# Second dense attention: unread products in the tiles without weighted sums, and the projections, turns and values moved there

## The chip, the cores and the metric

The kernel runs on one core of a Trainium2 chip. The core has TensorE (matrix products; the profile calls it PE), VectorE (DVE), ScalarE (ACT), GpSimd (POOL) and a queue for DMAs that SyncE (SP) issues. The engines run side by side, each works through its own instructions in order, and they wait for one another by semaphores. The metric is the device time of one execution, in microseconds, lower is better.

## What is computed

The program is a model of four layers over 4 x 1024 tokens of width 128. The part that matters here is the attention of the second layer: 16 heads of width 8, four batches, with a gate on the weights in place of a softmax.

```python
q = _split_heads(x @ Wq.T + bq)
k = _split_heads(x @ Wk.T + bk)
v = _split_heads(x @ Wv.T + bv)
scores = jnp.einsum('bhqd,bhkd->bhqk', q, k) / scale
scores = jax.nn.sigmoid(scores - mu) * jnp.exp(scores)
scores = scores / jnp.sum(scores, axis=-1, keepdims=True)
out = jnp.einsum('bhqk,bhkd->bhqd', scores, v)
...
return out @ Wo.T + bo
```

## The kernel before, in words

`attention()` serves both the first layer (`first` true) and the second (`first` false); the change concerns the second. Its heads are taken in 32 pairs, p = 0 to 31, eight for each batch (b = p // 8, i = p % 8). A pair has 2 heads x 2 halves of the queries x 8 blocks of 128 keys, 32 score products of 128 x 512 (line 506). They are made twice: once for the exponential and once for the sigmoid, in two halves of the pair's time (`ps` 0 and 1). Which of the two functions comes first alternates with p, so ScalarE loads a table once a pair, ahead of the second half.

Each half has 11 tiles of three products (the last has two); through a pair they are counted by `at`, 0 to 21. For a tile TensorE makes its scores into one of two sets of three PSUM banks (0 to 2, 3 to 5). ScalarE applies the function to the whole tile (line 671). In the first half it writes into P, 32 blocks of weights. In the second it writes into one of three gate buffers (SGM), and VectorE multiplies the block of P by it (line 822); ScalarE may write a gate buffer again when the multiplication three tiles before is done. TensorE's weighted sums (`pv`, line 591: P times the values, four products for each block of keys, each recorded as two) follow every second tile: blocks 0 to 2 after tiles 16, 18 and 20, blocks 3 to 7 after tiles 0, 2, 4, 6 and 8 of the next pair. Tiles 9 to 15 have none. Bank 6 collects the sums. VectorE copies them out (`evac`, line 829), TensorE transposes the copy (`divide`, line 599) and VectorE divides by the sum of the weights (lines 834 and 840).

Everything else on TensorE in this attention uses bank 7 alone, the ring MISC: `divide`; the next batch's projections `qk` (line 519; VectorE adds the bias, line 749; GpSimd's `split`, lines 924 to 927, cuts the result in three bf16 parts, and SP sends them to DRAM, line 948, from where `fetch` brings a batch's rows back, line 971); its values `v` (line 528, VectorE line 805); its normalised rows, scaled by `xa` (VectorE, line 787) and turned by `xt` (TensorE line 536, VectorE line 793); and for the batch before, `turn` (line 608, VectorE's copy line 850) and `proj` (line 615, VectorE's residual add line 859). `take()` keeps for each bank which event ends its last use: whoever takes the bank next waits for that event first.

`order()` yields all steps in one order, and every engine walks through it and does its own part, so a step's place in it is its place in every engine's queue. A step that comes right after a tile of the second half stands on VectorE behind that tile's multiplication, on TensorE behind that tile's scores and ahead of the next tile's. Before the change the steps beside the tiles come from `spread(p, k)` and `norms(p, k)` at the ends of groups k = 0 to 7 (three tiles, for k = 3 and 7 two): projections in pairs i = 1 at k = 2, 5, 7 and i = 2 at k = 2, values in i = 5 at k = 5 and 7, turns and projections of the output in i = 0 at k = 4 to 7, `divide` at k = 3.

Of the kernel before, what the change touches and what calls it, by code (L numbers as in the profile page):

```python
# [15 lines left out]
NB = 4  # L16
# [128 lines left out]
def program(nc, a, out):  # L145
    ctx = ExitStack()
    with ctx:
# [22 lines left out]
        def take(e, bank, key, *until):  # L170
            return core.banks.take(e, bank, key, *until)
# [124 lines left out]
        def attention(first, rows, held, wq, wk, wv, bq, bk, bvb, wo, extra, load, row, gb=None, nested=None):  # L296
# [4 lines left out]
            with ExitStack() as c:  # L301
# [72 lines left out]
                def norms(p, k):  # L374

                    b = {0: 1, 7: 2, 15: 3}.get(p)
                    if p == 0 and k == 0:
                        yield "scales", 3, 1
                        yield "xn", 2
                        yield "xn", 3  # L380
                    if b and k in (1, 4):
                        yield "xa", 2 * b + k // 4
                    if b and k in (2, 5):
                        yield "xt", 2 * b + k // 4
                    if 2 <= p < 6 and k == 6:
                        yield "xn", p + 2
                    if p == 6 and k == 6:
                        yield "bias",

                def order():  # L390

                    for p in range(NP):
                        for k in range(8):
                            if nested:
                                for item in nested.opening(8 * (p - 30) + k):
                                    yield "second", *item
                            if p % 4 == 0 and k == (4 if first else 0) and p // 4 + 1 < NU:
                                yield "fetch", p // 4 + 1
                            if first:
                                if k == 1 and p:  # L400
                                    yield "evac", p - 1
                                yield "step", p, k
                                if k or p:
                                    yield ("pv", p, k - 1) if k else ("pv", p - 1, 7)
                                if k == 0 and 2 <= p + 1 < NP:
                                    yield "parts", p + 1
                                if k == 3 and p + 1 < NP:
                                    yield "send", p + 1
                            else:
                                for ti in range(2 if k % 4 == 3 else 3):  # L410
                                    yield "tile", p, k // 4, 3 * (k % 4) + ti
                                    at = 11 * (k // 4) + 3 * (k % 4) + ti
                                    if at > 15 and at % 2 == 0:
                                        yield "pv", p, (at - 16) // 2
                                    if p and at < 9 and at % 2 == 0:
                                        yield "pv", p - 1, 3 + at // 2
                                if k == 2 and p:
                                    yield "evac", p - 1
                            if k == 3 and p:
                                yield "divide", p - 1  # L420
                            if mix and p and k % 2 == 0 and 4 * (p - 1) + k // 2 < NC + 4:
                                yield "row", 4 * (p - 1) + k // 2
                            yield from spread(p, k)
                            if not first:
                                yield from norms(p, k)
                    if not first:
                        for kb in range(3, 7):
                            yield "pv", NP - 1, kb
                    yield "pv", NP - 1, 7
                    yield "evac", NP - 1  # L430
                    yield "divide", NP - 1
                    for what in ("turn", "proj"):
                        for j in range(2):
                            yield what, NB - 1, j
                    if nested:
                        for item in nested.opening(16):
                            yield "second", *item

                def spread(p, k):

                    b, i = p // 8, p % 8
                    if i == 0 and b and k >= 4:
                        yield ("turn", "proj")[k % 2], b - 1, (k - 4) // 2
                    if b + 1 < NB and i in (1, 2, 3) and k in (2, 5, 7):
                        f = 3 * (i - 1) + (2, 5, 7).index(k)
                        if f < 4 * NX:
                            q = f // NX
                            yield "qk", b + 1, q // 2, q % 2, f % NX
                            if f % NX == NX - 1:
                                yield "split", b + 1, q // 2, q % 2  # L450
                    if b + 1 < NB and i == 5 and k in (5, 7):
                        yield "v", b + 1, (k - 5) // 2

                def gated(p, ps):

# [31 lines left out]
                def pe_steps(e, ring, early, base):  # L487
                    n = 0
# [21 lines left out]
                    def one(what, *i):  # L510
                        nonlocal n, ring
                        if what == "qk":
                            b, qi, hf, x = i
# [48 lines left out]
                        elif what == "tile":  # L562
# [10 lines left out]
                                last = score(bk + x, p, y // 4, y % 2, y // 2 % 2, KG if gated(p, ps) else KS)  # L573
                            last.then_inc(*SC.up((what, *i)))
                            SC.at["unit", p // 4] = SC.n
                        elif what == "pv":
                            p, kb = i
                            e.wait_ge(DV, ("v", p // 8, 1))
                            e.wait_ge(DV, "zeroed")
                            if first:  # L580
                                e.wait_ge(PW, (p, kb, 1, 1))
                            else:
                                e.wait_ge(DG, (p, (4 * kb + 3) // 3))
                            if kb == 0:
                                take(e, PVB, ("pv", p), (AC if first else DV, ("os", p)))
                            for side in range(2):
                                for hf in range(2):
                                    gq = 32 * (2 * side + hf)
                                    x = 2 * hf + side
                                    src = P[(8 * p + kb) % 4][:, x, :] if first else P[:, 4 * kb + x, :]  # L590
                                    t = e.op.matmul(PS[gq:gq + 9, PVB, :], Vx[p // 8 % 2][:, kb, 8 * side + p % 8, :],  # L591
                                                    src, start=kb == 0, stop=kb == 7)
                            t.then_inc(*PV.up((p, kb)))
                        elif what == "divide":
                            p, = i
                            bm = take(e, ring.next(), ("divide", p), (DV, ("att", p)))
                            e.wait_ge(AC if first else DV, ("os", p))
                            for k in range(4):
                                t = e.op.transpose(PS[:, bm, k * 128:(k + 1) * 128], OS[:, k * 128:(k + 1) * 128],
                                                   ident[:])  # L600
                            t.then_inc(*PM.up(("divide", p)))
                        elif what == "turn":
                            b, j = i
                            bm = take(e, (ends if b == NB - 1 else ring).next(), ("turn", b, j),
                                      (AC if first else DV, ("turn", b, j)))
                            e.wait_ge(DV, ("att", 8 * b + 7))
                            for k in range(4):
                                t = e.op.transpose(PS[:, bm, k * 128:(k + 1) * 128], ATT[:, 4 * j + k, :], ident[:])
                            t.then_inc(*PM.up(("turn", b, j)))
                        elif what == "proj":  # L610
                            b, j = i
                            bm = take(e, (ends if b == NB - 1 else ring).next(), ("proj", b, j), (DV, ("proj", b, j)))
                            e.wait_ge(AC if first else DV, ("turn", b, j))
                            for k in range(4):
                                t = e.op.matmul(PS[:, bm, k * 128:(k + 1) * 128], ATT_T[j][:, 128 * k:128 * k + 128],
                                                wo, start=True, stop=True)
                            t.then_inc(*PM.up(("proj", b, j)))
# [2742 lines left out]
```

## Time and profile before

| | |
|---|---|
| runs, device time | 3975.29, 3975.39, 3980.74 us; median 3975.39 |
| the profiled execution, its span | 3981.0 us |
| TensorE busy in the span | 83% |
| VectorE, ScalarE busy | 67%, 65% |
| the second attention, by its activations (line 671) | 1097.7 to 2152.1 us |

The profile is of one execution, and its own time is known by its span. The shares are means over stages with different limits; a stage's limit is read in a window of that stage.

### The profile page before, as it was taken

How to read it: one execution, taken by the hardware profiler on the slowest of the kernel's cores; microseconds unless marked ns; L12 is line 12 of the kernel's file. 1: busy time of each engine (PE TensorE's matmuls, PEld its weight loads, DVE VectorE, ACT ScalarE, POOL GpSimd, SP SyncE). 2: the span in 40 equal slices, each digit the busy share in tenths (PEclk: the TensorE clock that was granted, in tenths of full speed). 3: DMA queues.
4: the chain of work that ended last, by engine and by line, in shares of the span. 5: the costliest groups of instructions: out<-in, count | busy, mean ns of one | idle time of the engine just before them, and what ended most of it. 6: DMA issues, size and time to landing. Idle time of an engine off the chain costs nothing. (4 is left out here: it accounts for less than half of the span.)

```text
span 3981.0 us, 53292 instructions
## 1 busy us (share of the span) xinstructions
PE 3298.0 (83%) x19900; PEld 1452.0 (36%) x19900; DVE 2648.5 (67%) x4288; ACT 2568.8 (65%) x4226; POOL 1415.7 (36%) x1418
## 2 busy tenths in 40 slices
PE   7989899999877777777777898889888999677777
PEld 4665222222211111111111566456654466323334
DVE  5235899999666666566565776467766423478887
ACT  2212777778889989899896787378743323325554
POOL 0530782010120110010001897189820442408886
PEclk9999999999978888888888999899988999888877
DMA  4121231110111000010100111011102022380001
GB/s 137 40 70 46 56 52 33 22 30 18 34 33 16 17 16 17 20 28 1 16 1 16 28 37 34 19 29 37 37 25 66 25 61 51 62 103 0 1 19 25
DMA packets 139703, 137.32 MB, mean 34 GB/s; under 512 B 41864, under 2 KB 104372, under 8 KB 139444
## 3 DMA queue, kind: packets, MB, share of 16 engines
q1 hardware_dynamic: 130420, 115.94, 13.5%
q0 software_dynamic: 8192, 16.79, 1.8%
q8 instruction: 157, 2.57, 0.3%
q10 hardware_dynamic: 832, 1.18, 0.2%
q14 instruction: 102, 0.84, 0.1%
HBM read 64.90 MB, written 33.82 MB: 25 GB/s over the span
## 5 line engine op out<-in xcount | busy, mean ns | idle before, releaser
L506 PE MATMUL PS<-t 50*128 50x512 bf16 (+2 forms) x3072 | 782.3, 428 | 290.8 <-ACT t L671 242.9
L671 ACT ACTIVATE t<-PS 128x1536 f32<-128x1536 f32 (+1 forms) x704 | 931.6, 1439 | 79.8 <-PE PS L506 73.7
L822 DVE TENSOR_TENSOR t<-t 128x1536 f32<-128x1536 f32 (+1 forms) x352 | 577.6, 1709 | 112.9 <-ACT t L671 112.8
L729 DVE TENSOR_REDUCE t<-PS 128x1 f32<-128x1024 f32 x512 | 602.7, 1218 | 49.3 <-PE PS L498 42.6
L652 ACT ACTIVATE t<-PS 128x512 f32<-128x512 f32 x1024 | 529.5, 605 | 129.0 <-PE PS L506 128.3
L591 PE MATMUL PS<-t 128*9 128x512 f32 x4096 | 574.1, 635 | 3.8 <-DVE t L822 1.6
L506 PEld LDWEIGHTS PS<-t 50*128 50x128 bf16 (+2 forms) x3072 | 156.1, 97 | 1063.8 <-ACT t L671 693.7
L1976 POOL TENSOR_TENSOR t<-t 128x512 f32<-128x512 f32 x128 | 159.8, 1269 | 559.0 <-ACT t L1841 557.5
L498 PE MATMUL PS<-t 48*128 48x512 bf16 x1024 | 339.8, 388 | 8.4 <-DVE t L729 5.2
L1301 POOL DMA_INDIRECT scr<-t x128 | 126.5, 988 | 303.8 <-DVE t L1292 140.8
L924 POOL CAST t<-t 128x512 bf16<-128x512 f32 x32 | 34.7, 1085 | 463.9 <-DVE t L749 461.9
L1863 ACT ACTIVATE t<-PS,t 128x128 f32<-128x128 f32 x512 | 180.3, 379 | 11.6 <-DVE t L1937 11.3
L829 DVE COPY t<-PS 128x512 f32<-128x512 f32 x32 | 22.1, 692 | 235.6 <-PE PS L591 235.6
L2837 PE MATMUL PS<-t 128*128 128x512 f32 x192 | 140.3, 822 | 46.0 <-ACT t L2938 24.4
L1310 POOL DMA_INDIRECT t<-scr,t x128 | 126.4, 988 | 136.6 <-DMA scr<-t 102.4
L899 POOL TENSOR_SCALAR t<-t 128x16 f32<-128x16 f32 x32 | 8.2, 255 | 446.7 <-DVE t L729 446.7
L1420 PE MATMUL PS<-t 128*128 128x320 f32 x512 | 156.1, 455 | 1.6 <-DVE t L1467 0.9
L2995 POOL TENSOR_TENSOR t<-t 128x256 f32<-128x256 f32 x124 | 105.6, 852 | 142.9 <-ACT t L2975 135.5
L1446 ACT ACTIVATE t<-PS 128x640 f32<-128x640 f32 x64 | 45.1, 704 | 164.6 <-PE PS L1420 164.6
L1753 PE MATMUL PS<-t 128*128 128x512 f32 x256 | 131.6, 640 | 7.9 <-DVE t L1918 7.9
L2999 POOL TENSOR_TENSOR t<-t 128x256 f32<-128x256 f32 x124 | 134.4, 1117 | 2.4
L591 PEld LDWEIGHTS PS<-t 128*9 128x9 f32 x4096 | 61.5, 89 | 201.8 <-issue 178.5
(399 smaller groups left out, 6249.7 us busy)
## 6 DMA issues: line engine op xcount, KB each, us to landing
t<-scr SPq DMA_DIRECT2D x384, 64.0 KB
t<-t SPq DMA_DIRECT2D x128, 128.0 KB, 2.3
scr<-t SPq DMA_DIRECT2D x96, 128.0 KB, 1.8
t<-t SPq DMA_DIRECT2D x16, 512.0 KB, 11.6
scr<-t SPq DMA_DIRECT2D x2, 2560.0 KB
t<-scr SPq DMA_DIRECT2D x16, 320.0 KB, 3.9
scr<-t SPq DMA_DIRECT2D x16, 320.0 KB, 2.7
t<-t SPq DMA_DIRECT2D x68, 32.0 KB, 2.0
```

The lines of the kernel that those rows point to most:

```text
L498: t = e.op.matmul(PS[:, base[side] + hf, :], Qx[p // 4 % 2][lo:lo + KP, j, qc * 128:qc * 128 + 128], Kx[p // 4 % 2][lo:lo + KP, j, hf * 51 ...
L506: return e.op.matmul(PS[:, bk, :], Kx[p // 4 % 2][lo:lo + rows, j, kb * 128:kb * 128 + 128], Qx[p // 4 % 2][lo:lo + rows, j, hf * 512:hf * ...
L591: t = e.op.matmul(PS[gq:gq + 9, PVB, :], Vx[p // 8 % 2][:, kb, 8 * side + p % 8, :], src, start=kb == 0, stop=kb == 7)
L652: e.op.activation(P[x % 4][:, 2 * hf + side, :], PS[:, bank((what, p, k, side, hf)), :], ACT.Exp, scale=S8).then_inc(*PW.up((p, k, side, hf)))
L671: e.op.activation(dst, PS[:, bk:bk + nu, :], ACT.Sigmoid if gated(p, ps) else ACT.Exp, scale=S8).then_inc(*(AC if ps else PW).up((what, *i)))
L729: e.op.tensor_reduce(MX[p % 2][:, side, qc:qc + 1], PS[:, b0:b0 + 2, :].rearrange("p a n -> p (a n)"), AX, ALU.max).then_inc(*DV.up(("max" ...
L822: e.op.tensor_tensor(o, o, SGM[(11 * p + t) % 3][:, 0:nu, :], ALU.mult).then_inc(*DG.up((p, t)))
L1420: t = e.op.matmul(PS[:, b + hf, 0:320], ws[x % slots][i][:, f * 128:(f + 1) * 128], XE[x % 2][:, 320 * hf:320 * hf + 320], start=True, sto ...
L1863: e.op.activation(PB[i][:, h, :], PS[:, SB + h % 2, 128 * (h // 2):128 * (h // 2) + 128], ACT.Exp, bias=mx[i][:, h:h + 1], accum_out=su[i] ...
L1976: e.op.tensor_tensor(sn[:, :, :, lo:lo + 32], x[:, :, :, 32 - lo:64 - lo], TS[:, n % 8, :, lo:lo + 32].unsqueeze(2).broadcast_to([128, 2, ...
L2837: return e.op.matmul(PS[:, b, :], w1[:, 128 * k:128 * k + 128], XT[:, 512 * j:512 * j + 512], start=True, stop=stop)
L2999: op.tensor_tensor(to[:, m], sh[:, :, 8 * m:8 * m + 8, 0:C].rearrange("p n d c -> p n c d"), QL[:, :, :, ns].rearrange("p d c n -> p n c d ...
```

## The change

In the second attention `spread` is no longer called, and a new generator `between(p, at)` runs after every tile. It yields `divide` after tile 10 (the place it had), and the moved steps in tiles 9 to 15: `turn` after 11 and 12 and `proj` after 14 and 15 (i = 0), `qk` with its `split` after 9 and 12 (i = 1 and 2), `v` after 9 and 12 (i = 5), `xt` after 9 and 15 (p = 0, 7 and 15). `xa` goes from k = 1 and 4 to k = 1 and 3. A new step `fill` has TensorE take the MISC bank and make n score products into it that nothing reads: 2, 2, 7, 2, 2, 2 after tiles 9, 11, 12, 13, 14 and 15, less 2 or 4 where a moved step stands, none where nothing is left. Only TensorE does anything for `fill`. The first attention is left as it was.

```diff
--- before.py
+++ after.py
@@ -378,10 +378,8 @@
                         yield "scales", 3, 1
                         yield "xn", 2
                         yield "xn", 3
-                    if b and k in (1, 4):
-                        yield "xa", 2 * b + k // 4
-                    if b and k in (2, 5):
-                        yield "xt", 2 * b + k // 4
+                    if b and k in (1, 3):
+                        yield "xa", 2 * b + k // 3
                     if 2 <= p < 6 and k == 6:
                         yield "xn", p + 2
                     if p == 6 and k == 6:
@@ -414,14 +412,16 @@
                                         yield "pv", p, (at - 16) // 2
                                     if p and at < 9 and at % 2 == 0:
                                         yield "pv", p - 1, 3 + at // 2
+                                    yield from between(p, at)
                                 if k == 2 and p:
                                     yield "evac", p - 1
-                            if k == 3 and p:
+                            if first and k == 3 and p:
                                 yield "divide", p - 1
                             if mix and p and k % 2 == 0 and 4 * (p - 1) + k // 2 < NC + 4:
                                 yield "row", 4 * (p - 1) + k // 2
-                            yield from spread(p, k)
-                            if not first:
+                            if first:
+                                yield from spread(p, k)
+                            else:
                                 yield from norms(p, k)
                     if not first:
                         for kb in range(3, 7):
@@ -450,6 +450,30 @@
                                 yield "split", b + 1, q // 2, q % 2
                     if b + 1 < NB and i == 5 and k in (5, 7):
                         yield "v", b + 1, (k - 5) // 2
+
+                def between(p, at):
+
+                    b, i, cost = p // 8, p % 8, 0
+                    if at == 10 and p:
+                        yield "divide", p - 1
+                    if i == 0 and b and at in (11, 12, 14, 15):
+                        yield ("turn", "proj")[at > 13], b - 1, at - 14 if at > 13 else at - 11
+                        cost = 2
+                    if b + 1 < NB and i in (1, 2) and at in (9, 12):
+                        yield "qk", b + 1, i - 1, at // 12, 0
+                        yield "split", b + 1, i - 1, at // 12
+                        cost = 4
+                    if b + 1 < NB and i == 5 and at in (9, 12):
+                        yield "v", b + 1, at // 12
+                        cost = 4
+                    b = {0: 1, 7: 2, 15: 3}.get(p)
+                    if b and at in (9, 15):
+                        yield "xt", 2 * b + at // 15
+                        cost = 2
+
+                    n = {9: 2, 11: 2, 12: 7, 13: 2, 14: 2, 15: 2}.get(at, 0) - cost
+                    if n > 0:
+                        yield "fill", p, n
 
                 def gated(p, ps):
 
@@ -573,6 +597,11 @@
                                 last = score(bk + x, p, y // 4, y % 2, y // 2 % 2, KG if gated(p, ps) else KS)
                             last.then_inc(*SC.up((what, *i)))
                             SC.at["unit", p // 4] = SC.n
+                        elif what == "fill":
+                            p, n_ = i
+                            bm = take(e, ring.next(), (what, p))
+                            for _ in range(n_):
+                                score(bm, p, 0, 0, 0)
                         elif what == "pv":
                             p, kb = i
                             e.wait_ge(DV, ("v", p // 8, 1))
```

## Rows read from the trace of the kernel before

**Rows 1.** The page: the span, and the granted clock in its 40 slices.

```profile
span 3981.0 us, 53292 instructions
...
PEclk9999999999978888888888999899988999888877
```

**Rows 2.** Two windows: PE, PEld, DVE, ACT, POOL busy; PEclk; DMA share; GB/s.

```profile
1114.01:2134.72 1020.71, 777.51 (x4257) 150.36 (x4256) 630.80 (x554) 942.11 (x714) 73.26 (x49) 0.84 0.07 15
1620.00:1640.00 20.00, 14.71 (x102) 2.76 (x95) 10.86 (x11) 19.51 (x16) 0.00 (x0) 1.00 0.39 80
```

**Rows 3.** Waits in that attention: who, for whom, us in total, times, longest.

```profile
ACT t L671 <- PE PS L506: 73.7, 49, 3.9
ACT t L671 <- DVE t L822: 3.9, 14, 0.8
...
PE PS L615 <- DVE t L850: 7.5, 3, 2.5
```

**Rows 4.** Timeline of ScalarE, pair 23: start, us, engine, line, xcount, [idle before].

```profile
1874.28 1.28 ACT L671 ACT_TABLE_LOAD   x1
1875.58 8.16 ACT L671 ACTIVATE t<-PS 128x1536 f32<-128x1536 f32 x6
1884.96 21.00 ACT L671 ACTIVATE t<-PS 128x1536 f32<-128x1536 f32 x16 [1.22 <-PE PS L506]
1905.98 1.28 ACT L671 ACT_TABLE_LOAD   x1
```

**Rows 5.** Timeline of TensorE in pair 23.

```profile
1870.88 0.60 PE L506 MATMUL PS<-t 51*128 51x512 bf16 x3
...
1877.08 1.03 PE L506 MATMUL PS<-t 48*128 48x512 bf16 x3 [2.16 <-ACT t L671]
...
1882.07 1.89 PE L591 MATMUL PS<-t 128*9 128x512 f32 x8
...
1883.90 1.46 PE L506 MATMUL PS<-t 48*128 48x512 bf16 x6
```

**Rows 6.** Timeline of VectorE in pair 23.

```profile
1877.06 17.91 DVE L822 TENSOR_TENSOR t<-t 128x1536 f32<-128x1536 f32 x11 [3.34 <-ACT t L671]
```

**Rows 7.** Groups by line and shape in that attention: count, busy us, mean ns.

```profile
L822 DVE TENSOR_TENSOR t<-t 128x1024 f32<-128x1024 f32 x31 | 37.7, 1216 | 0.0
...
L749 DVE TENSOR_SCALAR t<-PS,t 128x512 f32<-128x512 f32 x12 | 9.0, 747 | 9.5 <-POOL t L927 7.4 <-PE PS L519 2.0
...
L793 DVE TENSOR_SCALAR t<-PS,t 128x512 f32<-128x512 f32 x6 | 4.8, 802 | 7.1 <-PE PS L536 7.1
```

**Rows 8.** Timeline of pair 27: multiplications, and ScalarE from its last tile.

```profile
2010.56 17.91 DVE L822 TENSOR_TENSOR t<-t 128x1536 f32<-128x1536 f32 x11 [3.34 <-ACT t L671]
...
2024.09 13.11 ACT L671 ACTIVATE t<-PS 128x1024 f32<-128x1024 f32 x10 [0.15 <-DVE t L822]
```

**Rows 9.** Timeline of pair 24: turns and projections of the output.

```profile
1909.74 1.11 PE L608 MATMUL PS<-t 128*128 128x128 f32 x4
...
1925.72 0.68 DVE L850 COPY t<-PS 128x512 f32<-128x512 f32 x1
...
1926.46 2.03 PE L615 MATMUL PS<-t 128*128 128x128 f32 x8 [2.48 <-DVE t L850]
...
1929.48 1.45 ACT L671 ACTIVATE t<-PS 128x1536 f32<-128x1536 f32 x1 [3.87 <-PE PS L506]
```

**Rows 10.** Timeline of pair 5: values.

```profile
1289.29 0.88 DVE L805 TENSOR_TENSOR t<-PS,t 128x128 f32<-128x128 f32 x4
...
1293.48 1.16 PE L528 MATMUL PS<-t 128*128 128x128 f32 x8
```

**Rows 11.** Timeline of pair 9: GpSimd's split, and VectorE beside the next one.

```profile
1409.99 0.61 POOL L924 CAST t<-t 128x512 bf16<-128x512 f32 x1 [102.03 <-DVE t L749]
...
1412.59 1.15 POOL L927 TENSOR_TENSOR t<-t 128x512 bf16<-128x512 f32 x1
...
1426.26 10.24 DVE L822 TENSOR_TENSOR t<-t 128x1536 f32<-128x1536 f32 x5 [0.63 <-ACT t L671]
```

## The prediction

> **What bounds the kernel now.** I began with the page: from slice 11 to 21 TensorE's granted clock reads 7 and 8 tenths, where the slices around it read 9 [rows 1]. The page's chain of waits follows only the end of the program, so it says nothing of this stage; the change lies in the second dense attention, and I took it by windows. From the first to the last table load of that stage, 1020.71 us, ScalarE is busy 942 us, TensorE 778 and VectorE 631, and the granted clock is 0.84, a mean of the two levels 2.4 and 1.2 GHz: about a third of the time is at the lower one [rows 2]. The list of waits says that ScalarE idled 73.7 us for TensorE's scores and 3.9 us for VectorE [rows 3]. Read alone, this promises up to 74 us for a TensorE that stays at full clock.
>
> The timeline of one pair of heads says otherwise. Pair 23 takes 31.70 us from table load to table load (1874.28 to 1905.98). In it ScalarE waits once for TensorE, 1.22 us, ahead of its seventh tile after the table load (at = 17) [rows 4]. That wait comes from the lower clock: three products span 0.60 us before the table load and 1.03 us after it, and a weighted sum takes 1.89 us [rows 5]. But VectorE, from the end of the first tile of this half, runs its eleven multiplications in 17.91 us in one piece, without a gap across that wait [rows 6]. The last is two thirds as long (1.22 us [rows 7]), so one takes (17.91 - 1.22)/10 = 1.67 us, while ScalarE's pitch is 8.16/6 = 1.36. There are three gate buffers, so the last tile (at = 21) cannot start before the eighth multiplication is done: 8 x 1.67 = 13.4 us after the first one began. In pair 27 the first multiplication starts at 2010.56, and the last tile at 2024.09, 13.5 later, after 0.15 us of waiting for VectorE [rows 8]. So in an ordinary pair VectorE sets when this half ends, and ScalarE's eleven tiles, the table load and the first gated tile set the rest. Had TensorE been 1.22 us earlier, ScalarE would wait those 1.22 us at the ring of three instead. The 1.22 us that 17 ordinary pairs show is worth nothing.
>
> What is above 31.70 us a pair? 31 periods of 31.70 are 982.7 us; the stretch of [rows 2] lasts 1020.7. So 38.0 us are extras, and they belong to the pairs with projections, values, turns or normalised rows in them: three with turns (8, 16, 24), six with projections, three with values, three with rows of the next batch (0, 7, 15). That is all that this change can win, or make worse.
>
> **The change part by part.** Times are counted from the start of the pair's first multiplication, call it A; tiles are numbered 0 to 21 as `at` numbers them, multiplications 0 to 10 (of tiles 11 to 21).
>
> *Ordinary pairs (17), the fills alone.* 17 unread products each (2, 2, 7, 2, 2, 2). A tile's scores alternate between two halves of the array's rows and start in pairs; at half clock six of them (three pairs) span 1.46 us and three (two pairs) 1.03, so a pair holds the array for 0.43, and at full clock for half of that, 0.21 [rows 5]. All fills use the same rows and cannot pair, so I price each at 0.43 and 0.21. At full clock a tile's scores and two fills take 2 x 0.21 + 2 x 0.21 = 0.84 us of a pitch of 1.36, and seven fills (1.5 us) lie under the table load and the tile behind it. Nothing is late; nothing is won either, as VectorE sets the half. The wait of the fills behind `divide` ends 0.7 us after its transposes, ahead of the table load's end: nothing. Cost 0, if the clock holds.
>
> *The fill at tile 12 behind a moved step.* The scratch bank is one. A fill there waits until VectorE has taken the last step's result out, and the step stands in VectorE's queue behind the multiplication of tile 12. Behind the waiting fill on TensorE stand the scores of tile 13, and for these waits ScalarE, and for ScalarE VectorE. The before kernel shows this form of wait: a projection of the output waited 2.48 us for VectorE's copy, and ScalarE, whose scores stood behind it, idled 3.87 us; after that idle time the projection ran at 1.2 GHz (2.03 us, against 1.16 for eight passes of the same size at full clock) [rows 9, 10].
>
> The Trainium skill (TensorE: Matmul & The Clock Gate, Part 3, under "What overlaps and what doesn't") says that only weight loads are pulled ahead, and that matmuls are strict FIFO. By it the fill holds up every score behind it; the wait of 2.48 us agrees. The same page ("Why this matters for your kernels") advises to leave no long idle gap between bursts, as the clock drops in one. By that alone the fills win; where they wait, they open such a gap.
>
> Six pairs with a projection (i = 1, 2 of three batches): multiplications 0 and 1 end at A + 3.34, the bias add takes 0.75 [rows 7], the wait ends at A + 4.15 (0.06 from VectorE's end to TensorE's start, as between 1926.40 and 1926.46 [rows 9]). TensorE has then been idle some 4 us, so the lower clock is what I take: 3 fills x 0.43, a tile's scores 1.03, 0.03 to ScalarE, 1.48 until the first multiplication (1875.58 to 1877.06 [rows 4, 6]): the third multiplication starts at A + 7.98, not A + 3.34. That is +4.64 a pair; with the full clock (0.21 and 0.60) +3.55. Behind it TensorE's pitch at half clock, 0.86 + 2 x 0.43 = 1.72, is about VectorE's 1.67, so no more is lost and nothing is caught up. GpSimd's split takes 3.75 us where VectorE is idle (1409.99 to 1413.74), and where it is not, five multiplications take 10.24 us instead of 4 x 1.67 + 1.22 = 7.9 [rows 11]; now the split falls into VectorE's new idle time, and that loss goes with the old extras. Its sends on SP's queue come at most half a pair later than before, and more than a pair ahead of the fetch that reads them: nothing.
>
> Three pairs with values (i = 5): the same with 0.88 [rows 10] for 0.75: +4.77, or +3.68.
>
> Three with turns: fill and turn wait one behind the other. The first copy ends at A + 1.67 + 0.68; the second turn, 1.11 us at half clock [rows 9], ends at 3.5; multiplication 1 at 3.94, the second copy at 4.62, then 5 fills, scores, ScalarE: 4.68 + 2.15 + 1.03 + 0.03 + 1.48 = 9.37, for 3.34. Multiplications 2 and 3 end at 12.71, the residual add of the first projection at 13.39. The second projection at tile 15 waits for it and takes 1.16 [rows 10]; with 0.06 ahead of it and 0.60, 0.03 and 1.48 behind it multiplication 5 starts at A + 16.72 instead of 8.35: +8.37 (by then the clock is taken as back). At full clock throughout +6.8.
>
> Three with rows: the second `xa` goes to VectorE's idle time (free), the second `xt` stays ahead of multiplication 7: +0.8 each [rows 7].
>
> Sum of the new extras, lower clock behind the wait: 6 x 4.64 + 3 x 4.77 + 3 x 8.37 + 3 x 0.8 = 69.7. Less the old 38.0: **+32 us**. Full clock behind the wait: 21.3 + 11.0 + 20.5 + 2.4 = 55.2, +17. I take the former, since the one wait of this kind in the rows had the lower clock behind it. The profiled execution has a span of 3981.0, beside a median of 3975.4 (3975.3 to 3980.7): 0.15% apart. I add to the median: 4007.
>
> **The rivals.**
> *The wait costs nothing (faster).* If the step's result were out of the bank before tile 13's scores are due, about A + 0.6, only VectorE's own insertions would count: 6 x 0.75 + 3 x 0.88 + 3 x 4 x 0.68 + 2.4 = 17.7, so 17.7 - 38.0 = -20, 3955. It decides at 3.5 us before the time worked out. For it: TensorE's whole wait for copies was 7.5 us in three [rows 3], and today the same steps sit in the ring without stopping it. Against: the order of VectorE's queue. If also VectorE didn't set the ordinary half, 17 x 1.22 more, 3934; against that stands the unbroken 17.91. Chance 0.13.
>
> *The clock falls all the same in ordinary pairs.* Seven fills at half clock last 3.0 us, and tile 13's scores are ready at A + 2.16 where ScalarE could take them at A + 1.24: the third multiplication is 0.33 late; if the clock stays down until the weighted sums, tile 17 makes it 1.6. 17 pairs: +6 to +27 beside the +32, 4013 to 4034. For it: in pair 23 the clock stayed down through four tiles of scores (1.03 us each, from 1877.08) until a weighted sum had run [rows 5]. Against: in the stretch of 1620 to 1640, tiles with a sum at every second one, it reads 1.00 throughout, and the fills put TensorE's work where a sum's would be [rows 2]. Chance 0.12.
>
> *The waits are shorter by half.* Then about 35 us of new extras replace 38.0: 3972 to 3983, no change. Nothing in the rows speaks for it. Chance 0.07.
>
> **How the numbers follow.** Forecast +32 with its own range 3992 to 4012: 0.68. A measurement of this kernel tells 0.2%, 8 us, from no change. Slower: 0.68 + 0.12 = 0.80; same 0.07; faster 0.13. The range: below, the full-clock bound (3992) with room for half a wait less, 3982; above, most of the second rival, 4024.
>
> **What would show it.** Pair 23's like still takes 31.70 us, with eleven multiplications in 17.91 and ScalarE now waiting for VectorE ahead of its last tiles. The granted clock of the stage rises. In the pairs with projections and values TensorE's products wait 4 us and more for lines 749 and 805, VectorE idles between its second and third multiplication, and those pairs take 36 us. Products of line 506 rise by 454 (17 x 17, 13 x 3, 11 x 9, 9 x 3). I am wrong if ordinary pairs get shorter than 31.70, or if ScalarE's 73.7 us go without a like wait elsewhere.

## The result, and the profile after

The changed kernel takes 4028.96 us (4025.8 to 4030.4, four runs) against 3975.68 for the kernel before (3975.3 to 3980.7): a ratio of 1.013, 95% interval 1.0116 to 1.0144. The forecast was 4007, range 3982 to 4024. It is slower, as forecast, but by 53 us and not by 32, and outside the range.

The two profiled executions differ by less, 4028.6 - 3981.0 = 47.6 us. In them the stretch from the first to the last table load of the stage has grown by 46.1 us, from 1020.7 [rows 2] to 1066.8; the first load comes 2.2 us later, and what follows the last is 0.6 us shorter. The other 6 us by which the medians differ were not traced to a place; the parts outside the stretch scatter by as much (in the profiled execution of experiment 2 they are 12 us shorter than in that of before, with the same code). So from here on the stretch is the measure.

The page of the kernel after, its span and the granted clock in the 40 slices; below it the busy times of the stretch (PE, PEld, DVE, ACT, POOL; then the granted clock, the DMA share, GB/s).

```profile
span 4028.6 us, 54171 instructions
...
PEclk9999999999988888888888899889998999897877
```

```profile
1116.18:2182.99 1066.81, 848.91 (x4698) 195.43 (x4695) 630.57 (x551) 942.77 (x713) 53.71 (x49) 0.86 0.08 15
```

TensorE is busy 71 us longer than before, and the granted clock of the stretch is 0.86 where it was 0.84. That is nearly nothing for 454 products whose only use is to hold the clock. The waits of the stage (who, for whom, us in total, times, longest) say where the 46 us went:

```profile
ACT t L700 <- PE PS L530: 121.0, 64, 6.6
```

```profile
PE PS L530 <- DVE t L778: 27.3, 6, 4.6
PE PS L530 <- DVE t L834: 13.4, 3, 4.5
PE PS L637 <- DVE t L879: 13.0, 3, 4.3
...
PE PS L530 <- DVE t L879: 3.5, 3, 1.2
```

Lines 530, 700, 778, 834 and 879 are 506, 671, 749, 805 and 850 of before. ScalarE waits 121.0 us for TensorE where it waited 73.7 [rows 3]. TensorE's fills wait six times for the bias add of a projection, 4.6 us each, and three times for the values, 4.5 us each; turns and the fills behind them wait 16.5 us for copies, where the waits for copies were 7.5 [rows 3].

An ordinary pair (22), after: ScalarE, then VectorE, then TensorE.

```profile
1919.06 1.28 ACT L700 ACT_TABLE_LOAD   x1
1920.36 8.16 ACT L700 ACTIVATE t<-PS 128x1536 f32<-128x1536 f32 x6
1929.74 5.48 ACT L700 ACTIVATE t<-PS 128x1536 f32<-128x1536 f32 x4 [1.22 <-PE PS L530]
1935.38 15.37 ACT L700 ACTIVATE t<-PS 128x1024 f32<-128x1024 f32 x12 [0.15 <-DVE t L851]
1950.76 1.28 ACT L700 ACT_TABLE_LOAD   x1
```

```profile
1921.84 17.91 DVE L851 TENSOR_TENSOR t<-t 128x1536 f32<-128x1536 f32 x11 [3.34 <-ACT t L700]
...
1921.86 1.03 PE L530 MATMUL PS<-t 48*128 48x512 bf16 x5 [0.86 <-ACT t L700]
...
1923.20 3.72 PE L530 MATMUL PS<-t 48*128 48x512 bf16 x13 [0.31 <-ACT t L700]
...
1926.85 1.89 PE L620 MATMUL PS<-t 128*9 128x512 f32 x8
```

It still takes 31.70 us (1919.06 to 1950.76), with eleven multiplications in 17.91 us as in [rows 6], and the 1.22 us wait ahead of tile 17 is still there [rows 4]. The fills did fill TensorE: from 1923.20 it runs 13 products without a pause. But a weighted sum still takes 1.89 us [rows 5]. The granted clock of the two stretches around its fall:

```profile
1918.20:1922.40 4.20, 3.34 (x19) 1.24 (x20) 0.86 (x3) 4.17 (x4) 0.00 (x0) 1.00 0.00 0
1923.20:1926.80 3.60, 3.60 (x13) 0.83 (x13) 3.60 (x3) 3.60 (x3) 0.00 (x0) 0.50 0.00 0
```

The clock fell between the two stretches, in the midst of the fills, and stayed at 1.2 GHz while TensorE was busy for all of 3.60 us. The Trainium skill (TensorE: Matmul & The Clock Gate, "Why this matters for your kernels") advises against long idle gaps between bursts of products. Here the longest gap in this pair ahead of the fall was 0.86 us, so avoiding gaps was not enough with these products, and the measurement decides.

A pair with a projection (2), after:

```profile
1189.10 3.43 DVE L851 TENSOR_TENSOR t<-t 128x1536 f32<-128x1536 f32 x2 [2.33 <-ACT t L700]
...
1192.45 0.75 DVE L778 TENSOR_SCALAR t<-PS,t 128x512 f32<-128x512 f32 x1
...
1193.25 6.58 PE L530 MATMUL PS<-t 48*128 48x512 bf16 x21 [4.55 <-DVE t L778]
...
1195.60 2.79 ACT L700 ACTIVATE t<-PS 128x1536 f32<-128x1536 f32 x2 [5.19 <-PE PS L530]
...
1197.08 6.76 DVE L851 TENSOR_TENSOR t<-t 128x1536 f32<-128x1536 f32 x4 [3.89 <-ACT t L700]
...
1199.76 1.90 PE L620 MATMUL PS<-t 128*9 128x512 f32 x8
...
1202.65 19.88 ACT L700 ACTIVATE t<-PS 128x1536 f32<-128x1536 f32 x15 [1.27 <-PE PS L530]
...
1204.14 5.09 DVE L851 TENSOR_TENSOR t<-t 128x1536 f32<-128x1536 f32 x3 [0.29 <-ACT t L700]
```

This is the wait of the forecast, link by link. VectorE multiplies twice from 1189.10, adds the bias at 1192.45, and at 1193.25 the fills and all scores behind them begin, after TensorE has been idle for 4.55 us. ScalarE has stood 5.19 us, and VectorE multiplies again at 1197.08, A + 7.98, which is the time that was worked out. What was not worked out are the last three lines: the sum at 1199.76 runs at half clock, tile 17 waits 1.27 us for it, and VectorE, which covered that wait before, stands idle 0.29 us. The time that each kind of pair takes, from the starts of the table loads in the traces:

| kernel | ordinary (16) | projections (6) | values (3) | turns (3) | rows (3) | stretch |
|---|---|---|---|---|---|---|
| before | 31.70 to 31.93 | 31.70 to 34.73 | 33.2 to 33.7 | 37.1 to 40.0 | 33.2 to 33.9 | 1020.7 |
| after | 31.70 to 31.74 | 36.99 to 37.14 | 37.21 to 37.27 | 41.99 to 42.90 | 32.4 to 33.2 | 1066.8 |

The seventeenth ordinary pair, 31, has no table load behind it, so its time is not in the stretch.

### The profile page after: what moved, and what is told of

It is laid out like the page before. It is cut to its first block and busy times, and to the rows that moved or that the text cites. A ratio compares the mean times of both kernels' runs of the same rounds, so it can differ in the third digit from the quotient of the medians.

```text
span 4028.6 us, 54171 instructions
## 1 busy us (share of the span) xinstructions
PE 3376.9 (84%) x20354; PEld 1499.7 (37%) x20354; DVE 2649.6 (66%) x4288; ACT 2569.4 (64%) x4226; POOL 1397.2 (35%) x1418
## 5 line engine op out<-in xcount | busy, mean ns | idle before, releaser
L530 PE MATMUL PS<-t 48*128 48x512 bf16 (+2 forms) x3526 | 865.0, 430 | 246.7 <-ACT t L700 151.7
L700 ACT ACTIVATE t<-PS 128x1536 f32<-128x1536 f32 (+1 forms) x704 | 932.3, 1438 | 124.9 <-PE PS L530 121.0
L530 PEld LDWEIGHTS PS<-t 48*128 48x128 bf16 (+2 forms) x3526 | 205.4, 99 | 1064.6 <-ACT t L700 559.7
L953 POOL CAST t<-t 128x512 bf16<-128x512 f32 x32 | 19.5, 609 | 524.6 <-DVE t L778 522.6
L1892 ACT ACTIVATE t<-PS,t 128x128 f32<-128x128 f32 x512 | 180.3, 379 | 11.7 <-DVE t L1966 11.3
```

The costliest lines, as they stand in the source:

```text
L530: return e.op.matmul(PS[:, bk, :], Kx[p // 4 % 2][lo:lo + rows, j, kb * 128:kb * 128 + 128], Qx[p // 4 % 2][lo:lo + rows, j, hf * 512:hf * ...
L700: e.op.activation(dst, PS[:, bk:bk + nu, :], ACT.Sigmoid if gated(p, ps) else ACT.Exp, scale=S8).then_inc(*(AC if ps else PW).up((what, *i)))
L1892: e.op.activation(PB[i][:, h, :], PS[:, SB + h % 2, 128 * (h // 2):128 * (h // 2) + 128], ACT.Exp, bias=mx[i][:, h:h + 1], accum_out=su[i] ...
```

## The experiments

All times of pairs and stretches below are taken in the same way.

**1. Fills in ordinary pairs only.** In the changed kernel:

```diff
                     n = {9: 2, 11: 2, 12: 7, 13: 2, 14: 2, 15: 2}.get(at, 0) - cost
+                    b, i = p // 8, p % 8
+                    if i == 0 and b or i in (1, 2, 5) and b + 1 < NB:
+                        n = 0
```

> The changed kernel with fills left only in pairs in which no projection, value or turn stands (17 ordinary pairs and the three with normalised rows); the moved steps stay where the change put them. Theory (the fill that waits behind a moved step is the price): projections then cost 0.75 us a pair and values 0.9, turns about 6, normalised rows 0.8, so the extras of the stage are 6 x 0.75 + 3 x 0.9 + 3 x 6 + 3 x 0.8 = 28 us instead of the 84 of the changed kernel, and the time is 3975.7 - 38 + 28 = 3966 us. Rival (the moved steps themselves are late in their new places, whatever stands behind them): the pairs with projections stay at 37 us and the time stays over 4015.

Measured: 3999.38 us, 1.0051 of before (1.0034 to 1.0068); stretch 1039.1. That is 33 us over the 3966 that was expected. Pairs with values fell from 37.2 to 32.49, as the theory has it, and turns to 38.5 to 39.3, a little above its 37.7. But pairs with projections stayed at 35.7 to 36.9. So the waiting fill is the price of the values and of part of the turns, and the projections have a price of their own.

**2. Fills alone.** The kernel before, with the same table of fills in every pair and every step in its old place:

```diff
+                                    if {9: 2, 11: 2, 12: 7, 13: 2, 14: 2, 15: 2}.get(at):
+                                        yield "fill", p, {9: 2, 11: 2, 12: 7, 13: 2, 14: 2, 15: 2}[at]
```

> The kernel before with the same fills in every pair and every other step left in its old place. Theory: ordinary pairs stay at 31.70 us since VectorE sets them; only in the three pairs with turns does a fill stand right behind a step (the fills behind tile 14 wait for the copy of the first turn), 2 to 3 us each, so 3976 to 3986 us. Rival (the unread products cost time wherever they are): 20 pairs lose 0.5 us or more each and the time is over 3990. Rival (full clock is what counts): 17 pairs gain 1.2 us, 3955.

Measured: 3994.72 us, 1.0034 (1.0021 to 1.0047); stretch 1031.1. Ordinary pairs (31.7 to 31.95) and pairs with values and projections are as before, turns take 40.4 to 43.2, 3.2 to 3.3 more than before, together 9.8 of the 10.4 us by which the stretch grew. The profiled execution itself took 3981.2 us, the fastest of the six (the others 3992.3 to 3998.2), so the trace explains the growth of the stretch and not the whole median. By the number the first rival (over 3990) would be right and the theory (3976 to 3986) wrong. By the pairs both rivals fall: ordinary pairs lose nothing and gain nothing. Unread products cost nothing where nothing waits for them; beside turns, where steps wait for TensorE, they do cost.

**3. Moves alone.** The changed kernel, with the last three lines of `between` (the fill) taken out.

> The changed kernel without any fill: the moved steps alone. Theory: the same as with fills in ordinary pairs only, 3966 us, within 8 us of it, because fills in ordinary pairs neither hold the clock nor delay anything. Rival (the moved steps are the price): over 4015.

Measured: 3997.05 us, 1.0044 (1.0027 to 1.006); stretch 1035.6, where 1010 was expected. The stretch is 14.9 us longer than before with no fill at all, so the moves alone are about a third of the 46.1. Neither side was right: values 32.49 and turns 38.5 to 39.6 as the theory says, projections 35.1 to 36.5 as the rival says. VectorE and GpSimd in pair 2:

```profile
1183.29 0.74 DVE L775 TENSOR_SCALAR t<-PS,t 128x512 f32<-128x512 f32 x1
1183.95 14.51 DVE L848 TENSOR_TENSOR t<-t 128x1536 f32<-128x1536 f32 x7
...
1184.10 2.07 POOL L950 CAST t<-t 128x512 bf16<-128x512 f32 x1 [4.06 <-DVE t L775]
...
1190.96 2.55 POOL L953 TENSOR_TENSOR t<-t 128x512 bf16<-128x512 f32 x1
```

Without the wait the projection is taken out at 1183.29, and GpSimd's split runs beside the multiplications: it takes 9.4 us (1184.10 to 1193.51) where it took 3.75 beside an idle VectorE [rows 11], and seven multiplications take 14.51 us instead of 11.7. The Trainium skill (GPSIMD Engine Reference, in its table of figures) says that GpSimd shares its SBUF interfaces with VectorE and contends with VectorE's instructions that have two SBUF inputs. The multiplications are such, and the trace agrees: both engines are slower side by side, and pairs with values, which have no split, stay at 32.49. So a projection behind tile 12 costs 3.4 to 4.8 us without the fill too: with it the price is the wait, in which the split is free, without it the split.

**4. Fills over all rows.** In the changed kernel:

```diff
-                                score(bm, p, 0, 0, 0)
+                                e.op.matmul(PS[:, bm, 0:128], XT[:, 128:256], XT[:, 0:128], start=True, stop=True)
```

> The changed kernel with each unread product replaced by a float32 product over all 128 rows and 128 columns (the same time on the array: 512 column passes). Question: do the fills fail to hold the clock because they use 48 of 128 rows? If yes, the granted clock of the stage rises from 0.86 to over 0.95, the wait of 1.2 us ahead of tile 17 goes from ordinary pairs, and ordinary pairs still take 31.70 us because VectorE sets them; behind the waiting fills the half clock ends sooner, so pairs with projections cost 3.6 to 4.7 us rather than 5.4, turns 7 to 8.4 rather than 10 to 11: 4010 to 4020 us. If the clock set ordinary pairs, 17 x 1.2 us would go besides: under 3998. If the rows don't matter, the clock stays at 0.86 and the time at 4029.

Measured: 4051.65 us, 1.0179 (1.0161 to 1.0196); stretch 1096.1 at a granted clock of 0.91. Ordinary pairs: the clock holds, and they take 31.70 (one of 16, in which it fell, took 33.25). Pairs with projections take 38.8 to 39.5, with values 39.0 to 39.6 and with turns 43.7, 1 to 2 us worse where 1 to 3 better was expected: behind the wait the clock is at half all the same, and there two such fills take 1.22 us, where two of the 48-row kind were priced at 0.86. A tile's scores with its two fills then come every 2.11 us, against VectorE's 1.67, so that TensorE falls behind at each of tiles 13 to 15. The forecast of the time was wrong, and the question about the rows is answered in part only: the new fills hold the clock in ordinary pairs, but they differ from the old ones in the type of the numbers as well as in the rows, and no run here changes one of the two alone.

**5. The steps in first halves.** The changed kernel, with `between` holding `divide`, the first `xt` (behind tile 9, as it was) and only these, and no fill:

```diff
+                    if b and i in (1, 2) and at in (5, 7):
+                        yield ("turn", "proj")[i - 1], b - 1, (at - 5) // 2
+                    if b + 1 < NB and (i, at) in ((1, 9), (2, 9), (3, 5), (3, 9)):
+                        q = ((1, 9), (2, 9), (3, 5), (3, 9)).index((i, at))
+                        yield "qk", b + 1, q // 2, q % 2, 0
+                        yield "split", b + 1, q // 2, q % 2
+                    if b + 1 < NB and i in (5, 6) and at == 9:
+                        yield "v", b + 1, i - 5
...
+                    g = {1: 1, 8: 2, 16: 3}.get(p)
+                    if g and at == 5:
+                        yield "xt", 2 * g + 1
```

> The kernel before with the beside-steps moved to first halves of pairs, where VectorE multiplies nothing, and no fills: turns behind tiles 5 and 7 of pair i = 1, projections of the output behind 5 and 7 of i = 2, projections behind tile 9 of i = 1 and 2 and tiles 5 and 9 of i = 3, values behind tile 9 of i = 5 and 6, the second turned rows behind tile 5 of the next pair. Theory (what a step costs is what it puts ahead of the eighth multiplication): nothing stands there any more, every pair takes 31.70 us, the stretch of 31 pairs 983 to 986 us instead of 1020.7, and the time is 35 to 38 us under the kernel before. Rival (the first half has no room on TensorE beside a sum at every second tile): 0.57 us for each of the 21 steps, 12 us, and only 26 us are won. Rival (moving doesn't matter): no change.

Measured: 3944.31 us, 0.9911 (0.9895 to 0.9928), 33 us faster than before; stretch 985.4, that is 35.3 us shorter. All pairs but five stand at 31.7 to 31.9, the rest at 32.0 to 32.4. The extras were a matter of what stands ahead of the eighth multiplication, as the theory has it.

**6. The same with full-row fills.** Added to 5, with fills of the kind of 4 (of two weight matrices):

```diff
+                    n = {9: 2, 11: 2, 12: 7, 13: 2, 14: 2, 15: 2}.get(at, 0)
+                    if at == 9 and (p in (0, 7, 15) or b + 1 < NB and i in (1, 2, 3, 5, 6)):
+                        n = 0
```

> The same with unread float32 products over 128 rows in tiles 9 to 15 of every pair, none where a step stands in tile 9, so no fill waits for more than the division of the pair before. Theory: the clock of the stage rises from about 0.85 to over 0.97 and the 1.2 us wait ahead of tile 17 goes in all pairs, yet pairs stay at 31.70 us, since VectorE's eight multiplications behind three gate buffers set the half: within 8 us of the run without fills. Rival (the clock sets the pair): 31 x 1.2 = 38 us faster than without fills.

Measured: 3954.7 us, 0.994 (0.9923 to 0.9956), 10 us over experiment 5 where at most 8 was expected; stretch 996.5 at a granted clock of 0.98. A pair of it (29):

```profile
2047.78 8.17 ACT L701 ACTIVATE t<-PS 128x1536 f32<-128x1536 f32 x6
...
2049.82 0.71 PE L605 MATMUL PS<-t 128*128 128x128 f32 x4
...
2053.84 1.05 PE L621 MATMUL PS<-t 128*9 128x512 f32 x8
...
2056.12 1.45 ACT L701 ACTIVATE t<-PS 128x1536 f32<-128x1536 f32 x1 [0.18 <-DVE t L852]
...
2057.79 1.45 ACT L701 ACTIVATE t<-PS 128x1536 f32<-128x1536 f32 x1 [0.21 <-DVE t L852]
```

ScalarE goes on behind six tiles without TensorE's 1.2 us, the sum takes 1.05 us, and ScalarE waits for VectorE instead, 0.18 and 0.21 us ahead of each tile. In total it waits 138 times for VectorE and 17 times for TensorE:

```profile
ACT t L701 <- DVE t L852: 29.3, 138, 0.2
ACT t L701 <- PE PS L531: 12.3, 17, 1.6
```

23 of the 31 periods stay within 0.6 us of 31.70, and in each of them the granted clock reads 1.00: at full clock an ordinary pair is no shorter. Eight take 32.8 to 33.8, which is the 11 us that it loses to 5, and those are the eight in which the clock falls: it reads 0.90 to 0.95 over them. In pair 29 it falls at 2061.6, behind tile 21's scores, where ScalarE waits for VectorE and TensorE has little to do, and costs time in the next first half. Why it falls in these pairs and not in the others stays open. The rival, 38 us faster, falls.

**7. Full-row fills and a fourth gate buffer.** Added to 6, from pair 6 on:

```diff
+                def gate(x):
+
+                    if x < 66:
+                        return SGM[x % 3], x - 3
+                    y = x - 66
+                    if y % 4 == 3:
+                        return XT[:, 0:1536].rearrange("p (a n) -> p a n", a=3), x - 4 if y > 3 else -1
+                    return SGM[y % 4], x - 4 if y > 3 else x - 3
```

> The same as the run with full-row fills, with a fourth gate buffer from pair 6 on (in the rows of the first two batches that are read by then). Theory: with both limits gone ScalarE runs the second half at its own pitch, the last tile starts 12.1 us behind the first multiplication instead of 13.5, and 26 pairs take 30.3 us: 36 us faster than with three gates. Rival (the ring of three does not bind): no change against three gates.

Measured: 3910.53 us, 0.9829 (0.9812 to 0.9845), the fastest of all, 66.5 us under the kernel before; stretch 954.3, that is 42 us shorter than with three gates. Pairs from 6 on take 30.16 to 30.82. ScalarE then runs through:

```profile
1949.81 28.86 ACT L713 ACTIVATE t<-PS 128x1536 f32<-128x1536 f32 x22
1978.69 1.28 ACT L713 ACT_TABLE_LOAD   x1
```

22 tiles in one piece and a table load: the pair is bound by ScalarE alone. The clock falls in four pairs, 0, 1, 3 and 5, all ahead of the fourth buffer, and in none behind it.

**8. A fourth gate buffer without fills.** Experiment 5 with the gates of 7.

> Steps in first halves, four gate buffers from pair 6 on, no fills. Theory: TensorE's wait of 1.22 us at half clock is now what sets the half, so pairs take 31.5 us, 0.2 us less than with three gates: 5 us in 26 pairs, hard to tell. If fills without the fourth gate and the fourth gate without fills both win nothing, and both together 36 us, the two limits stood side by side, 0.15 us apart.

Measured: 3935.3 us, 0.9895 (0.9879 to 0.9912); stretch 980.1, 5.3 us less than 5; ordinary pairs 31.5. Full clock alone takes nothing off a pair, the fourth gate alone 0.2 us, both together 1.5: two limits, side by side.

**9. The wait filled with work.** In the nine pairs with projections or values the fills behind tile 12 and later are replaced, in the changed kernel:

```diff
+                    if i in (1, 2, 5) and b + 1 < NB and at > 11:
+                        n = 0
+                        if at == 12:
+                            yield "hold", p
...
+                            for _ in range(24):
+                                e.op.matmul(PS[:, PVB, 0:128], wo, wv, start=True, stop=True)
```

> The changed kernel, where in the nine pairs with projections or values the waiting fill behind tile 12 (and the later fills) is replaced by 24 unread float32 products over 128 rows into bank 6, which nothing holds there: TensorE's scores of tile 13 are as late as behind the wait (24 x 0.21 = 5.1 us, to A + 4.6), but the engine works through the delay. Theory (the part that was priced too low is the half clock that stays until the first weighted sum): the clock holds, the third multiplication starts at A + 6.7, tile 17 waits for nothing, and these pairs take 35.1 to 35.5 us instead of 37.0 to 37.3. Rival (something else in these pairs, such as the split on GpSimd or VectorE's own step): they stay over 36.3 us, the delay of 4.6 us being the same.

Measured in a single execution, of 4021.26 us: stretch 1056.5; values 35.6 to 35.9 (37.2 with the wait), projections 36.1 (37.0 to 37.1). Pair 2 of it:

```profile
1189.22 5.52 PE L610 MATMUL PS<-t 128*128 128x128 f32 x48
...
1189.78 3.43 DVE L862 TENSOR_TENSOR t<-t 128x1536 f32<-128x1536 f32 x2 [2.33 <-ACT t L711]
...
1195.31 5.53 ACT L711 ACTIVATE t<-PS 128x1536 f32<-128x1536 f32 x4 [4.22 <-PE PS L535]
...
1196.79 12.52 DVE L862 TENSOR_TENSOR t<-t 128x1536 f32<-128x1536 f32 x7 [2.92 <-ACT t L711]
...
1198.69 1.05 PE L631 MATMUL PS<-t 128*9 128x512 f32 x8
```

The delay is of the same kind, though not of quite the same length, with TensorE at work through it and the granted clock at 1.00: the third multiplication starts at A + 7.01 (1196.79 - 1189.78), ScalarE stands 4.22 us and not 5.19, the sum takes 1.05 us and nothing waits ahead of tile 17. A value pair is 3.9 to 4.2 us over the ordinary and not 5.6. The values came out 0.1 to 0.4 over what was expected and the projections 0.6, just under the rival's 36.3: their split now overlaps a little with the multiplications, seven of which take 12.52 us instead of 11.7. So of the 5.6 us some 1.3 to 1.7 are, by estimate from these two delays, the half clock behind the wait, of which I had priced 1.1.

**10. The fills in bank 6.** The changed kernel, where fills behind tiles 11 to 15 go into the bank of the weighted sums, which is free there:

```diff
+                            if at_ > 10:
+                                e.wait_ge(DV, "zeroed")
+                                bm = take(e, PVB, (what, p), *core.banks.until.get(PVB, ()))
```

> The changed kernel with the fills behind tiles 11 to 15 put into bank 6, which is free there between the copy of the last pair's sums and the first sum of this pair: the same 48-row products, none of which waits for a moved step. Theory: the price of the waits goes, as in the run with fills in ordinary pairs alone: pairs with values 32.5 us, projections 36 to 36.9 us (their split still runs beside VectorE's multiplications), turns 39 to 41: the stretch of 31 pairs 1035 to 1046 us instead of 1066.8, 20 to 30 us faster than the changed kernel. Rival (the fills cost by their work, not by their wait): 1066 us.

Measured: 4004.97 us, 1.0063 (1.0046 to 1.0079); stretch 1045.6: values 32.49, projections 35.6 to 36.9, turns 41.3 to 41.7. The same products in the same places cost 21 us less when they wait for nothing. They are not free in the pairs with turns, where steps and fills share a TensorE at half clock (41.5 against 39 without fills).

## Why the prediction was wrong

The ground was right. The 31.70 us of an ordinary pair are set by VectorE behind three gate buffers: after the change they are the same to 0.01 us in most pairs, they stay so with the clock at full (4, 6), and they fall to 30.2 only with both the clock and a fourth buffer (7, 8). The 1.22 us wait was worth nothing, as forecast. That the fills cost nothing in these pairs came out too, but its condition, "if the clock holds", did not: there the figure was right by luck.

The 38.0 us of extras were the whole stake, and where they come from was right: experiment 5, with the same steps in first halves, wins 35.3 of them.

The price of the waits was right up to the third multiplication: A + 7.98 was worked out and measured in pair 2, A + 9.37 in pair 24. There the half clock behind the wait was part of the sum, and it was there.

What failed is what comes behind, "no more is lost and nothing is caught up" for projections and values, and "by then the clock is taken as back" for turns. In the nine pairs the first weighted sum still runs at half clock and delays tile 17, by 1.27 us in pair 2. I had read that very wait in ordinary pairs and set it to nothing, because VectorE covers it there. In these pairs VectorE had just been idle 4 us, so most of the cover was gone. In pair 2 the last tile starts at A + 18.99 (four tiles of 1.36 behind 1202.65), while VectorE's eighth multiplication would have been done at A + 18.0 (7.98 and six of 1.67). The wait is not paid in full: 5.3 to 5.6 us a pair instead of 4.64 and 4.77, together 6.8 us. Experiment 9 bears this out for values: without the half clock behind the delay the wait ahead of tile 17 is gone, and the pair is 1.3 to 1.7 us shorter. In the pairs with turns the second projection and the scores behind it ran at half clock (read from pair 24; no run takes the half clock alone out of these pairs):

```profile
1953.54 1.76 DVE L851 TENSOR_TENSOR t<-t 128x1536 f32<-128x1536 f32 x1 [3.34 <-ACT t L700]
...
1962.91 3.43 DVE L851 TENSOR_TENSOR t<-t 128x1536 f32<-128x1536 f32 x2 [4.74 <-ACT t L700]
...
1966.99 2.07 PE L644 MATMUL PS<-t 128*128 128x128 f32 x8 [1.36 <-DVE t L888]
...
1969.00 1.03 PE L530 MATMUL PS<-t 51*128 51x512 bf16 x3
...
1971.55 3.63 DVE L851 TENSOR_TENSOR t<-t 128x1536 f32<-128x1536 f32 x2 [1.75 <-ACT t L700]
```

The projection takes 2.07 instead of 1.16 and the scores 1.03 instead of 0.60. The sixth multiplication (number 5) starts at 1971.55, A + 18.0, where 16.7 was worked out; with what follows, which was not followed link by link, the three pairs cost 10.3 to 11.2 us each instead of 8.4, together 7.0. The pairs with rows add 0.5. So the new extras are 84 us and not 69.7, less 38.0: 46.1 us in the stretch. The change of the medians, 53.3 us, is 21.6 over the sum of 31.7. Of these, 13.8 are the two terms and 0.6 the other pairs; 1.5 lie outside the stretch of the two profiled executions, and the last 5.7 are the difference between those executions and the medians, which the range did not allow for.

The second rival, a clock that falls all the same in ordinary pairs, came true and cost nothing there; that the measured time lies in its 4013 to 4034 is chance. It had the clock fall ahead of the seven fills; it fell behind them, about A + 1, and a tile's scores with two fills then fit closely enough into VectorE's pitch. The other two rivals, no wait and a wait half as long, fell with the wait, which was as long as the order of VectorE's queue made it. The Trainium skill (TensorE: Matmul & The Clock Gate, Part 3, "What overlaps and what doesn't") has matmuls strict FIFO, and the fills agree: in pair 2 the scores stood 4.55 us behind products that nobody reads.

One sentence on the split was right for the changed kernel only: that its loss goes into VectorE's new idle time. It hid that a projection in this place costs most of it without the fill too: 3.4 to 4.8 us, of the 5.3 to 5.4 with it (3).

## What to carry to other kernels

Before a wait is counted as a gain, look whether another engine runs unbroken across it: then it is worth nothing, and it is paid, in part or in full, in every place where that engine is held up. Work that nobody reads still waits for its bank, in order, and all behind it waits too; give it a bank that is free at that time. Put what takes an engine's time where that engine has none of its own work, and count what two engines that slow each other down cost there.

## What the runs showed of the hardware

In pair 22 of the changed kernel the granted clock fell to 0.50 after TensorE had worked through bf16 products of 48 rows from 1918.19 on, with no gap over 0.86 us. In pair 2 it had fallen in the idle time, and it stayed at 0.50 through 6.58 us without a pause from 1193.25, 21 products of fills and scores. With float32 products over all 128 rows as fills (experiment 6) it read 0.98 over the stretch and 1.00 in 23 of 31 periods. I had not expected the kind of product to matter; whether it is the rows or the type, no run here tells.

Two engines slowed each other: GpSimd's split took 9.4 us beside VectorE's multiplications and 3.75 beside an idle VectorE, and seven multiplications took 14.51 us instead of 11.7.
